# A graph-attention edge loop: who weighs the gathered rows, GpSimd or VectorE

**Profile.** One profiled execution on the slowest core, in us unless ns is written; L12 is line 12 of the kernel. 1 busy time (PEld: TensorE's weight loads), 2 busy tenths in 40 slices (PEclk: granted clock), 3 DMA queues, 4 the chain that ended last, 5 costly groups with the idle time before them and its releaser, 6 DMA issues.

```text
span 1305.4 us, 18612 instructions
## 1 busy us (share of the span) xinstructions
PE 1030.4 (79%) x4668; PEld 751.1 (58%) x4669; DVE 811.1 (62%) x1718; ACT 506.5 (39%) x1318; POOL 617.6 (47%) x593
## 2 busy tenths in 40 slices
PE   3999999996976878857766776776777663999798
PEld 3877777774545656645554554554555541333587
DVE  3622222226892788867677776777776786777333
ACT  2234434333133453533443453353354102776053
POOL 3100000005730687887788788788888632333000
PEclk8799999998995697888897988888797786999599
DMA  7122322221310223333333332333333210000011
GB/s 246 33 100 104 128 99 99 120 112 67 104 30 3 63 73 92 88 86 83 92 88 80 92 86 80 92 92 83 85 86 93 69 49 0 0 0 0 1 44 54
DMA packets 38156, 97.77 MB, mean 75 GB/s; under 512 B 9300, under 2 KB 20306, under 8 KB 34899
## 3 DMA queue, kind: packets, MB, share of 16 engines
q0 software_dynamic: 20288, 57.31, 16.4%
q1 hardware_dynamic: 14094, 36.76, 7.2%
q10 hardware_dynamic: 3716, 3.15, 0.7%
HBM read 65.90 MB, written 31.29 MB: 74 GB/s over the span
## 4 chain that ended last, share of the span: by engine, by line
PE 44%; POOL 24%; DVE 14%; issue 10%; ACT 4%; DMA 2%; SPq 1%; DVEq 1%; POOLq 0%; ACTq 0%
POOL arena L428 20%; PE bank L772 14%; PE bank L858 6%; PE bank L1031 3%; PE bank L761 3%; DVE work L1155 3%; POOL arena L433 3%; PE bank L838 2%; DMA arena<-table,idx_stage 2%; PE bank L951 2%; PE bank L958 2%; ACT work L641 2%; PE bank L865 1%; DVE arena L1222 1%; PE bank L719 1%
## 5 line engine op out<-in xcount | busy, mean ns | idle before, releaser
L428 POOL DMA_INDIRECT arena<-table,idx_stage x416 | 438.9, 1055 | 122.7 <-issue 118.3
L572 ACT ACTIVATE work<-bank 128x512 f32<-128x512 f32 x104 | 62.1, 597 | 377.1 <-PE bank L838 377.1
L1222 DVE TENSOR_TENSOR arena<-arena,bank 128x264 f32 x416 | 177.4, 426 | 43.1 <-PE bank L858 32.1
L858 PE MATMUL bank<-arena,weights 128*128 128x264 f32 x576 | 186.6, 465 | 14.2 <-DVE arena L1222 8.2
L772 PE MATMUL bank<-arena,spare 128*128 128x264 f32 x800 | 189.4, 390 | 7.1 <-ACT arena L526 7.1
L772 PEld LDWEIGHTS bank<-arena,spare 128*128 128x128 f32 x800 | 149.1, 191 | 30.9 <-ACT arena L526 7.5
L858 PEld LDWEIGHTS bank<-arena,weights 128*128 128x128 f32 x576 | 117.0, 227 | 46.4 <-DVE arena L1222 18.7
L416 POOL TENSOR_TENSOR x_sb<-x_sb,bproj_b 128x6400 f32<-128x6400 f32 x1 | 13.7, 13709 | 256.7 <-PE bank L754 256.7
L1128 DVE COPY arena<-bank 128x264 f32<-128x264 f32 x100 | 43.3, 433 | 130.7 <-PE bank L772 130.7
L865 PE MATMUL bank<-adst,work 128*128 x832 | 110.5, 291 | 9.7 <-ACT work L572 5.3
L865 PEld LDWEIGHTS bank<-adst,work 128*128 128x128 f32 x832 | 104.1, 204 | 20.5 <-issue 18.7
(11 more groups left out here) (274 smaller groups left out, 1732.6 us busy)
## 6 DMA issues: line engine op xcount, KB each, us to landing
table<-arena SPq DMA_DIRECT2D x25, 1056.0 KB, 3.9
arena<-table,idx_stage POOLq DMA_INDIRECT x416, 2.8
x_sb<-in_x SPq DMA_DIRECT2D x1, 3072.0 KB
out<-spare SPq DMA_DIRECT2D x24, 128.0 KB
arena<-in_L_gnn_W ACTq DMA_DIRECT2D x1, 2048.0 KB
tiles<-arena SPq DMA_DIRECT2D x1, 1032.0 KB, 5.0
weights<-in_L_mix_Wkv ACTq DMA_DIRECT2D x1, 512.0 KB
weights<-in_L_ffn_W_x SPq DMA_DIRECT2D x1, 512.0 KB, 3.7
```

What stands on the lines that cost most here:

```text
L428: g.indirect_dma_start(rows[:, s, t, :], None, table_rows, bass.IndirectOffsetOnAxis(idx_stage[:, s, t:t + 1].bitcast(U32), 0)).then_inc(S ...
L572: s_.activation(ohT[:, q * 4:q * 4 + 4, :].rearrange("p t e -> p (t e)"), pb[0][:, :], ACT.Copy).then_inc(S("ohT_ready"), 1)
L858: mm(sums[(u * SG + t) % 3][:, 0:ROW], oh[mo][:, t, :], rows[:, slot, t, :], start=True, stop=True).then_inc(S("msg_ps"), 1)
L1222: tt(at, at, sums[(u * SG + t) % 3][:, 0:ROW], ALU.add).wait_op(S("acc_added"), added_before, "sem-ge").then_inc(S("acc_added"), 1)
```

**Starting point.**

| what | us |
|---|---|
| median of 3 runs | 1304.3 (1302.73 to 1305.61) |
| span of the profiled execution | 1305.4 |
| busy over the span: TensorE, VectorE, ScalarE, GpSimd | 1030.4, 811.1, 506.5, 617.6 |
| busy between 600 and 1035 us (435 us of the edge loop), same order | 308.63, 321.85, 176.34, 351.51 |
| granted TensorE clock in that stretch | 0.86 of full speed |

**Task.**

```python
h_all = jnp.einsum('nf,rof->rno', x, W).reshape(r, n, h, d)
h_src = h_all[edge_type, src]
h_dst = h_all[edge_type, dst]
scores = jnp.einsum('ehd,hd->eh', h_src, attn_src) + jnp.einsum('ehd,hd->eh', h_dst, attn_dst)
scores = jnp.where(scores > 0, scores, 0.2 * scores)
amax = jnp.maximum(segment_max(scores, dst), 0.0)
w = jnp.exp(scores - amax[dst])
w = w / (segment_sum(w, dst) + 1e-12)[dst]
out = segment_sum(h_src * w[..., None], dst)
```

**Change tried.** GpSimd no longer weighs: VectorE's second weighing takes tiles 8 to 15. GpSimd no longer copies the indices of a group to a staging tile: each gather reads its column of `idxT` at a fixed address, and the loop over groups is unrolled. A gather into a buffer that was used before waits for half of that buffer's messages at a time.

```diff
-        idx_stage = sb("idx_stage", [P, 3, SG], I32)
-        DVE_STEPS = 10
...
-            def gather(g_, s):
-                pool.wait_ge(S("msg_ps"), g_ * SG + SG)
-                own.link(g.tensor_copy(idx_stage[:, s, :], idxT[:, ds(g_ * SG, SG)]))
-                g.tensor_tensor(idle[:, 0:1], idle[:, 1:2], idle[:, 1:2], ALU.add)
+            def gather(g_):
                 for t in range(SG):
-                    g.indirect_dma_start(rows[:, s, t, :], None, table_rows,
-                                         bass.IndirectOffsetOnAxis(idx_stage[:, s, t:t + 1].bitcast(U32), 0)).then_inc(S(f"rows_here{s}"), 16)
-            def weigh(g_, s):
-                pool.wait_ge(S("w_ready"), g_ * 2 + 2)
-                m = rows[:, s, DVE_STEPS:SG, 0:F].rearrange("p t (h d) -> p t h d", h=H)
-                g.tensor_tensor(m, m, w_sb[:, DVE_STEPS:SG, :].unsqueeze(3).to_broadcast([P, SG - DVE_STEPS, H, D]), ALU.mult).then_inc(S("msg_ready_pool"), 1)
+                    if g_ >= 3 and t % 8 == 0:
+                        pool.wait_ge(S("msg_ps"), g_ * SG + t + 8)
+                    k = g_ * SG + t
+                    g.indirect_dma_start(rows[:, g_ % 3, t, :], None, table_rows,
+                                         bass.IndirectOffsetOnAxis(idxT[:, k:k + 1].bitcast(U32), 0)).then_inc(S(f"rows_here{g_ % 3}"), 16)
             for g_ in range(2):
-                gather(g_, g_)
+                gather(g_)
...
-            with pool.Fori(0, (NSG - 2) // 3) as i:
-                own.enter(i, 3)
-                for s in range(3):
-                    weigh(i * 3 + s, s)
-                    gather(i * 3 + s + 2, (s + 2) % 3)
-                own.leave((NSG - 2) // 3)
-            for g_ in range(NSG - 2, NSG):
-                weigh(g_, g_ % 3)
+            for g_ in range(2, NSG):
+                gather(g_)
...
-                        if t == DVE_STEPS:
-                            pe.wait_ge(S("msg_ready_pool"), g_ + 1)
...
                 def weigh(half):
                     dve.wait_ge(S("w_ready"), g_ * 2 + 2)
-                    t8 = slice(half * 8, min(half * 8 + 8, DVE_STEPS))
+                    t8 = slice(half * 8, half * 8 + 8)
```

More of the change, by code:

```diff
@@ L421, in _ @@
             pool.wait_ge(S("cols_taken"), KC)
-            def gather(g_, s):
-                pool.wait_ge(S("msg_ps"), g_ * SG + SG)
-                own.link(g.tensor_copy(idx_stage[:, s, :], idxT[:, ds(g_ * SG, SG)]))
-                g.tensor_tensor(idle[:, 0:1], idle[:, 1:2], idle[:, 1:2], ALU.add)
+            def gather(g_):
                 for t in range(SG):
-                    g.indirect_dma_start(rows[:, s, t, :], None, table_rows,
-                                         bass.IndirectOffsetOnAxis(idx_stage[:, s, t:t + 1].bitcast(U32), 0)).then_inc(S(f"rows_here{s}"), 16)
-            def weigh(g_, s):
-                pool.wait_ge(S("w_ready"), g_ * 2 + 2)
-                m = rows[:, s, DVE_STEPS:SG, 0:F].rearrange("p t (h d) -> p t h d", h=H)
-                g.tensor_tensor(m, m, w_sb[:, DVE_STEPS:SG, :].unsqueeze(3).to_broadcast([P, SG - DVE_STEPS, H, D]), ALU.mult).then_inc(S("msg_ready_pool"), 1)
+                    if g_ >= 3 and t % 8 == 0:
[3 more added lines that the diff above has]
+                                         bass.IndirectOffsetOnAxis(idxT[:, k:k + 1].bitcast(U32), 0)).then_inc(S(f"rows_here{g_ % 3}"), 16)
             for g_ in range(2):
-                gather(g_, g_)
+                gather(g_)
             pool.wait_ge(S("q_ps"), FC * (NCH + 1))
             g.memset(arena2[:, :], 0.0).then_inc(S("acc_zeroed"), 1)
-            assert (NSG - 2) % 3 == 0
-            with pool.Fori(0, (NSG - 2) // 3) as i:
-                own.enter(i, 3)
-                for s in range(3):
-                    weigh(i * 3 + s, s)
-                    gather(i * 3 + s + 2, (s + 2) % 3)
-                own.leave((NSG - 2) // 3)
-            for g_ in range(NSG - 2, NSG):
-                weigh(g_, g_ % 3)
+            for g_ in range(2, NSG):
+                gather(g_)
             pool.wait_ge(S("rden_ready"), 1)
```

**Predicted.** GpSimd paced the edge loop at 24.8 us; VectorE's cycle of 23.6 us would pace it after. Gaining 1.2 us in some 23 periods, 27 us, less about 1.6 us in the last group, gives 1279 us, range 1264 to 1295 us.

**Outcome.** The kernel now needs 3.3% less time.

The changed kernel takes 1260.85 us (median of 4 runs, 1259.56 to 1263.81) against 1303.87 us for the kernel before, run beside it: a ratio of 0.9669 with a 95% interval of 0.9654 to 0.9684, or 43 us less.

The account below looks back on a forecast made before the run.

Parts of the forecast that it names:

- what paced the loop before, and what paces it after: Edge loop: GpSimd sets the 24.8 us period before; after the change VectorE's own cycle does, at 23.6 us.
- the price of the weighing on VectorE: VectorE's second weighing, eight tiles in place of two: 2.29 us for 0.69 us, 1.60 us more.
- VectorE's waits for TensorE's sums: 22.1 us in the window; may grow, half a microsecond a turn costing 12 us, or may shrink.
- The step that failed: VectorE's cycle in the edge loop after the change: 24.8 - 2.8 + 1.6 = 23.6 us, above GpSimd's 21.8.
- The term of 2.8 us: VectorE's idle time before the score add, waiting for gathered rows: 64.4 us, 2.8 us a turn, gone after the change.
- The 1.6 us that it took off for the last group: Last group of the loop: its weighing is hidden by nothing, so the gain is about 1.6 us less.
- The rival named: Gathers issued from the unrolled program cost 0.3 us more each: GpSimd 26.6 us a group, about 1347 us; slower: 0.08.
- the 21.8 us a group: GpSimd's time for a group's 16 gathers at 1.36 us each, once weighing, copy and their wait are gone.

**Why the prediction fell short.**

**Right: what paced the loop before, and what paces it after.** The prediction said that GpSimd, with 16 gathers, a weighing and an index copy for each group, set the period of 24.8 us, that VectorE waited for gathered rows before its score add (the add of the gathered source scores, its first instruction that needs a group's rows), and that after the change VectorE's own cycle would set it. In the trace of the kernel after, VectorE never waits for gathered rows at the score add, and with a quarter of the gathers left out the changed kernel took 1260.08 us, as good as the 1260.85 us with all of them. GpSimd no longer paces. That VectorE alone does is not shown: between the first and the last score add it is the busiest engine, 464.89 of 551.20 us, but the chain that ended last goes back and forth between VectorE and TensorE (between 440 and 1000 us 27.2% of it are TensorE's products of the messages and 10.7% VectorE's weighings), and no run made the work of either shorter.

**Right: the price of the weighing on VectorE.** A weighing of eight tiles in place of one of two was put at 1.60 us a turn; 2285 ns after against 685 ns before is 1.60. VectorE's waits for TensorE's sums, which were feared to grow by half a microsecond a turn, grew by much less: from 32.1 to 35.1 us over the whole kernel, about 0.1 us a turn.

**The step that failed: VectorE's cycle was reckoned as 24.8 - 2.8 + 1.6 = 23.6 us, and it came to 22.97.** The term of 2.8 us was the idle time before the score add: what GpSimd cost VectorE in a turn. It was sized too small, because idle time is not all of that cost. While GpSimd weighed, VectorE's instructions that take both their inputs from SBUF (the on-chip memory that holds the rows and weights) stood still, and the record books that time as their duration and not as idle time. The score add is such an instruction. In 21 of 25 turns it became free to start when the last gather of the group landed, and by then GpSimd was weighing. The timeline of the kernel before around one score add, VectorE's score add and GpSimd's weighing (columns: start, duration, engine, line and operation; idle time before it in brackets):

```profile
837.64 1.04 DVE L1246 TENSOR_TENSOR work<-work,arena 128x128 f32<-128x128 f32 x1 [4.33 <-DMA arena<-table,idx_stage]
838.72 0.29 DVE L1247 SCALAR_TENSOR_TENSOR work<-work 128x128 f32<-128x128 f32 x1
```

```profile
834.76 0.95 POOL L428 DMA_INDIRECT arena<-table,idx_stage  x1 [0.30 <-issue]
835.73 2.79 POOL L433 TENSOR_TENSOR arena<-arena,work 128x1536 f32<-128x1536 f32 x1
```

The weighing ends at 835.73 + 2.79 = 838.52 us and the add at 837.64 + 1.04 = 838.68, 0.16 us later. In the last turn the add started only 0.51 us ahead of the weighing's end (1036.20 + 2.79 = 1038.99), took 0.67 us, and again ended 0.16 us after it:

```profile
1036.20 2.79 POOL L433 TENSOR_TENSOR arena<-arena,work 128x1536 f32<-128x1536 f32 x1
```

```profile
1038.48 0.67 DVE L1246 TENSOR_TENSOR work<-work,arena 128x128 f32<-128x128 f32 x1 [4.72 <-DMA arena<-table,idx_stage]
```

All 21 of these adds end 0.15 to 0.17 us after a weighing does. In the four first turns the add started after the weighing had ended, and took 0.29 us in the same kernel. So the add waits for the weighing's end, whenever it starts. VectorE's instructions with one input from SBUF and one from PSUM (the memory that TensorE writes its sums to), and its reductions with a single input, run beside a weighing at their usual length, here 0.68 and 0.69 us, just before an add that is held:

```profile
810.67 2.79 POOL L433 TENSOR_TENSOR arena<-arena,work 128x1536 f32<-128x1536 f32 x1
```

```profile
810.53 0.68 DVE L1227 TENSOR_TENSOR work<-bank,tyoh 128x512 f32<-128x512 f32 x1
811.25 0.69 DVE L1229 TENSOR_REDUCE work<-work 128x64 f32<-128x512 f32 x1
812.60 1.03 DVE L1246 TENSOR_TENSOR work<-work,arena 128x128 f32<-128x128 f32 x1 [0.67 <-DMA arena<-table,idx_stage]
```

The other reading, that an instruction released by a DMA is just recorded longer, is ruled out by the changed kernel with two more gathers a group: there VectorE waited 46.1 us for rows, GpSimd executed no vector instruction in the loop, and the add took 293 ns at most. With the weighing put back on GpSimd it took 1023 ns again, at the median. The Trainium skill has the rule that fits: "SBUF — State Buffer", section "Who interferes with whom", says that a VectorE instruction with two SBUF inputs contends with a GpSimd instruction that reads SBUF, and that one of them then blocks until the other is done. The trace agrees: 1.04 us against 0.29.

**What it was worth.** Over the 25 turns the add was busy for 23.0 us before and 7.3 us after: 15.7 us held. In the early turns GpSimd's weighing held VectorE's own weighing the same way (5.12 us in place of 2.29 in one turn, 2.84 in place of 0.69 in another); the two forms of the weighing took 83.2 us in 26 turns before, where 26 times 2.286 and 0.685 make 77.2: 6.0 us held. Two smaller holds were 2.5 us in the rescaling of the block's sum and 1.8 us in one small instruction of the last group. In all 26.0 us were held. Summed up, the change takes away 64.4 us of waiting and 26.0 us of holding, and adds 26 times 1.60, 41.6 us, which makes 48.8. VectorE's other idle time grew by about 5 us (its idle time as a whole fell by 59.0 and not by 64.4), 3.0 of them before the adds of TensorE's sums. That leaves some 43.5 us, against 43.9 between the two profiled spans and 43.0 between the medians. The prediction had the idle time and the price of the weighing, 64.4 less about 40, and gave 25 us. The held time, 26.0 us, less the 5 us by which other waits grew, is its miss of 18 within 3 us. The 1.6 us that it took off for the last group did not show: from the last score add to the end the kernel after took 264.7 us, against 266.9.

The row stood in the profile that the prediction used: 291 ns at least, 1042 at the median for one instruction of one shape. One shape that varies by 3.6 times asks what holds it, and the lowest of the three numbers is what it costs by itself.

**The main cause of the 43 us**, then: GpSimd's program for a group was longer than VectorE's cycle, so that VectorE waited 64.4 us for rows, and GpSimd's weighing, right behind its last gather of a group, held VectorE for 26.0 us more. Both are gone, for 41.6 us of weighing that VectorE does itself. The larger part is the weighing: moved alone, with the loop, the index copy and the wait for a whole buffer left, it brought the kernel to 1272.11 us, 30.7 of the 43 us. It ended the holding, with a score add of 291 ns at the median, and left 12.2 us of waits for rows in 6 turns. The copy taken out and the gathers unrolled, with the weighing left on GpSimd, gave 1287.6 us, 15.3 us less than before; 46.2 us of waits and an add of 1023 ns stayed.

**The rival named.** The way to a slower kernel was 0.3 us more for each unrolled gather. It did not come: busy and idle time together make 1.36 us a gather before (284.4 + 78.9 over 267) and 1.45 after (295.1 + 85.4 over 263, with 7.7 us of it waiting for a free buffer). But the 21.8 us a group that the prediction left GpSimd were too few. Without the wait for a buffer 16 gathers took 22.7 us, close under the period of 22.97, because VectorE's weighings now hold two of them (the last section shows it).

**What to carry to other kernels.**

Where one instruction of one shape shows a median far over its minimum, take the difference as a wait that hides in the busy column, look for what the other engines execute at its end, and add it to the idle time before costing a change. Elementwise work that GpSimd takes off VectorE is not free to VectorE when VectorE's next instruction reads two SBUF operands: here 75 us of GpSimd's weighing cost VectorE some 78 us (26.0 of holding, and the 52.2 of 64.4 us of waits that went when the weighing alone was moved), and doing it itself cost 42. It follows that an engine that feeds another through DMAs should do nothing between its last transfer and the consumer's use that holds the consumer up; a weighing left on GpSimd but placed elsewhere among its gathers was not tried.

**What the runs showed of the hardware that was not expected.**

The holding goes the other way too, and it reaches gathers. In the kernel after, 46 of 368 gathers in the loop, two in each group, take 1.9 to 3.1 us where most others take 0.95. The timeline of the kernel after, of GpSimd, and then VectorE's weighings in the same stretch:

```profile
805.77 0.95 POOL L426 DMA_INDIRECT arena<-table,idxT  x1 [0.30 <-issue]
807.02 2.07 POOL L426 DMA_INDIRECT arena<-table,idxT  x1 [0.30 <-issue]
809.39 0.95 POOL L426 DMA_INDIRECT arena<-table,idxT  x1 [0.30 <-issue]
810.65 0.95 POOL L426 DMA_INDIRECT arena<-table,idxT  x1 [0.30 <-issue]
811.90 0.95 POOL L426 DMA_INDIRECT arena<-table,idxT  x1 [0.30 <-issue]
813.16 2.14 POOL L426 DMA_INDIRECT arena<-table,idxT  x1 [0.31 <-issue]
```

```profile
805.98 2.28 DVE L1198 TENSOR_TENSOR arena<-arena,work 128x2048 f32<-128x2048 f32 x1
812.19 2.28 DVE L1198 TENSOR_TENSOR arena<-arena,work 128x2048 f32<-128x2048 f32 x1
```

Each long gather ends 0.83 us after a weighing does: 809.09 after 808.26, and 815.30 after 814.47; over all 46 it is 0.81 to 0.84 us. A gather that started just before the weighing, at 805.77 or 811.90, is not held. In the kernel before, with one long weighing a turn, one gather in 16 was long. So the moved weighing costs GpSimd about another 1 us a group in held gathers (16 times 57 ns); that was not on the path here, and in a kernel whose gathers pace it would be. VectorE's accumulating adds, with one input in PSUM, show no such thing: 426 ns before and after. "SBUF — State Buffer", section "Who interferes with whom", in the Trainium skill infers that a VectorE tensor_tensor leaves the issue of a DMA alone; for these gathers, whose indices lie in SBUF, the measurement says otherwise. That it is the read of the indices that is held was not tried.

The holding of VectorE may not be confined to instructions with two inputs from SBUF. In the last group of the kernel before, a small TENSOR_SCALAR with one input, 0.15 us in the kernel after, took 1.95 us and ended, at 1052.47, with GpSimd's weighing (1049.68 + 2.78 = 1052.46). It is one case, and why it was held was not tried.

```profile
1049.68 2.78 POOL L433 TENSOR_TENSOR arena<-arena,work 128x1536 f32<-128x1536 f32 x1 [10.69 <-ACT arena L601]
```

```profile
1050.52 1.95 DVE L1288 TENSOR_SCALAR work<-work 1x8 f32<-1x8 f32 x1
```
